# A graph layer and a small network on one core: SyncE counts landed gather chunks in pairs

**Profile.** The page is one execution under the profiler, slowest core; times in us unless marked ns, Lnnn a source line. Parts: engine busy times, 40 slices in busy tenths (PEclk is TensorE's granted clock), DMA queues, the critical chain, the costliest instruction groups (busy, mean ns, idle before and its releaser), DMA issues.

```text
span 1989.1 us, 28775 instructions
## 1 busy us (share of the span) xinstructions
PE 1662.1 (84%) x4076; PEld 700.0 (35%) x4077; DVE 1109.5 (56%) x4080; ACT 603.3 (30%) x1347; POOL 1088.7 (55%) x1099
## 2 busy tenths in 40 slices
PE   7999987888888788888887888788878887887885
PEld 4555533333333333333332333333323332332432
DVE  7566735557665755666657566566523322246444
ACT  7777521212111122121211122112133333343331
POOL 1000036766766766676656667666666666668700
PEclk9999998989898999998979999999899999999886
DMA  6333236656665666665656666666566666664223
GB/s 235 127 128 119 80 116 182 179 160 177 182 173 164 180 178 175 177 179 168 182 154 180 177 179 177 178 175 170 165 180 178 178 173 175 180 174 148 87 99 125
DMA packets 121762, 323.88 MB, mean 163 GB/s; under 512 B 20434, under 2 KB 39154, under 8 KB 121586
## 3 DMA queue, kind: packets, MB, share of 16 engines
q0 software_dynamic: 81920, 268.50, 47.7%
q1 hardware_dynamic: 39666, 53.48, 7.8%
HBM read 288.35 MB, written 33.55 MB: 162 GB/s over the span
## 4 chain that ended last, share of the span: by engine, by line
PE 67%; issue 14%; DVE 8%; SPq 4%; another core or an unknown queue 3%; DVEq 2%; DMA 1%; POOL 1%; ACT 1%; ACTq 1%; POOLq 0%
PE psum L1277 48%; PE psum L1162 11%; PE psum L1347 3%; DVE region L931 2%; SPq L469 2%; PE psum L1151 1%; DVEq L931 1%; SPq L480 1%; DVE region L840 1%; SPq L392 1%; DVE region L826 1%; DVE region L832 1%; POOL region L533 1%; PE psum L1313 1%
## 5 line engine op out<-in xcount | busy, mean ns | idle before, releaser
L1277 PE MATMUL psum<-region 128*128 x2552 | 1260.6, 638 | 270.6 <-issue 148.5
L533 POOL DMA_INDIRECT region<-h_rows,region x1024 | 1024.4, 1000 | 786.9 <-SPq L480 269.6
L1277 PEld LDWEIGHTS psum<-region 128*128 128x128 f32 x2552 | 479.3, 200 | 1005.1 <-issue 1003.1
L931 DVE SCALAR_TENSOR_TENSOR region<-region 128x128 f32 (+1 forms) x1276 | 447.6, 353 | 517.9 <-PE psum L1277 221.3
L690 ACT ACTIVATE x<-psum 128x512 f32<-128x512 f32 x192 | 114.7, 597 | 940.7 <-PE psum L1277 688.8
L1162 PE MATMUL psum<-region 128*128 128x512 f32 x512 | 230.2, 593 | 0.8 <-ACT region L592 0.8
L840 DVE COPY_PREDICATED region<-region 128x256 f32<-128x256 int32 x407 | 179.8, 442 | 1.6 <-DVE region L838 1.5
L673 ACT ACTIVATE psum<-x 128x512 f32<-128x512 f32 x256 | 153.7, 601 | 8.1
L826 DVE TENSOR_TENSOR region<-region 128x128 int32<-128x128 f32 x452 | 129.0, 285 | 24.9 <-ACT region L619 23.4
L834 DVE TENSOR_TENSOR region<-region 128x128 f32<-128x128 f32 x452 | 128.7, 285 | 7.4 <-DVE region L832 5.2
L838 DVE TENSOR_TENSOR region<-region 128x128 f32<-128x128 f32 x452 | 128.9, 285 | 0.0
(11 more groups left out here) (147 smaller groups left out, 648.9 us busy)
## 6 DMA issues: line engine op xcount, KB each, us to landing
x<-in_x SPq DMA_DIRECT2D x16, 1024.0 KB, 5.6
h_rows<-region SPq DMA_DIRECT2D x64, 256.0 KB, 2.0
region<-h_rows,region POOLq DMA_INDIRECT x1024
out<-x SPq DMA_DIRECT2D x4, 2816.0 KB, 10.3
out<-x SPq DMA_DIRECT2D x8, 640.0 KB, 3.4
region<-in_L_gnn_weight SPq DMA_DIRECT2D x1, 1024.0 KB, 5.7
region<-in_src SPq DMA_DIRECT2D x4, 128.0 KB, 2.5
region<-in_dst SPq DMA_DIRECT2D x4, 128.0 KB, 2.3
```

The costliest lines, as they stand in the source:

```text
L533: pool.indirect_dma_start(gathered[:, (c + 1) % RING, :], None, h_dram, bass.IndirectOffsetOnAxis(ap=dst_i[g][:, i:i + 1], axis=0),).then_ ...
L931: dve.scalar_tensor_tensor(spread[:, slot % SR, :], iota_n[:, bass.ds((tile - (g * T + 1)) * P, P)], src_f[g][:, bass.ds(chunk - (g * NC + ...
L1277: pe.matmul(banks[:, bass.ds(pe.snap(tile_wanted) % AGG, 1), :].rearrange("p t f -> p (t f)"), spread[:, slot % SR, :], gathered[:, bass.d ...
```

**Old kernel.**

| what | value |
|---|---|
| time, median of 3 | 1982.37 us |
| profiled execution, its time / its span | 1990.99 us / 1989.1 us |
| TensorE matmul busy | 1662.1 us (84%) |
| VectorE / ScalarE / GpSimd busy | 1109.5 / 603.3 / 1088.7 us |
| matmuls of the gathered chunks (L1277) | 2552 records, 1260.6 us busy, 270.6 us idle before them |
| their first and last start | 282.3 and 1829.9 us |
| gathers (L533) | 1024, 1024.4 us busy |
| granted TensorE clock, mean | 0.935 |

**Computes.**

```python
x = x + _L0_gnn_ref(_layernorm(x, axis=-1), L0_gnn_weight, src, dst, edge_weight)
# _L0_gnn_ref(x, weight, row, col, vals):
h = jnp.einsum('nf,ef->ne', x, weight)
msgs = vals[:, None] * h[col]
out = jax.ops.segment_sum(msgs, row, num_segments=N_NODES)

x = x + _L0_ffn_ref(_layernorm(x, axis=-1)[None], L0_ffn_W, L0_ffn_b)[0]
# _L0_ffn_ref: features read from columns of x, 7 layers of 160 x 160 with relu,
# one result column rounded to a nibble, and a one-hot of it added to x
```

**Modification.** The increment of the count of landed chunks moves to the odd chunks and adds two. The wait for each chunk's gather stays where it was, and so do the free slots' waits and increments.

```diff
             def landed(c):
 
                 sp.wait_ge(s_gat[c % RING], 16 * (c // RING + 1))
-                sp.sem_inc(s_landed, 1)
+                if c % 2:
+                    sp.sem_inc(s_landed, 2)
```

**After the run.** The edit cost 0.98% of the run time.

The changed kernel took 1996.49 us (median of 10 runs, 1989.32 to 2013.21), the kernel before 1980.32 us (10 runs, 1966.56 to 1986.4): a ratio of 1.0098, 95% interval 1.0065 to 1.0131, or 19 us more. Between the medians it is 16 us.

The account below looks back on a forecast made before the run. TensorE was taken to pace the gather-and-sum stage; 34 us of longer waits as upper size, plus a few us for short hiccups, less overlap and clock absorption, was taken as 24 us: 2006 us, range 1984 to 2040.

Parts of the forecast that it names:

- The size of the reserve: Gather-and-sum stage: TensorE's permitted work falls from about two chunks, 2.2 us, to one, 1.11 us, at even chunks.
- 61 waits for the count: TensorE's 75.5 us of waits for SyncE's landed count; about half on the wrong parity, 30 x 1.11 = 34 us upper size.
- the overlap that the prediction named: Gather-and-sum stage: some of the loss overlaps TensorE's waits for VectorE and issue; no separate size given.
- The increments removed: SyncE's loop: 512 semaphore increments of some 0.02 us saved on an engine that mostly waits, worth nothing.
- The rival forecast: SyncE limited by instruction rate in slow stretches; saved instructions shrink waits by 15 us, to about 1967 us; faster: chance 0.09.
- The smooth passes: SyncE's pass from its release to TensorE's next matmul took 0.5 us, so the shorter reserve still suffices in smooth running.
- its waits for something "remote": SyncE's hiccups, 69.1 us in 28 waits; each outlasting the reserve now costs up to one chunk more.
- an absorber of the loss: TensorE's clock: some of the loss is absorbed where it rests and recovers; no separate size given.

Follow-up runs that it names:

- the kernel with one chunk in reserve throughout: The kernel before, increments by one, with SyncE waiting for TensorE's steps of chunk c-1 in place of c-2 (BEHIND = 1): 2009.8 us, ratio 1.0059.

**Why the prediction was right, and where its steps were off.**

**The main cause.** The change cost 1.0% (ratio 1.0098, 1.0065 to 1.0131; 1.0076 when measured again) because it shortened TensorE's reserve of permitted work. SyncE waits for TensorE's steps of an earlier chunk between two landed chunks. By raising the count only at the odd chunk, it publishes each even chunk behind one such wait more. TensorE then held 0.89 steps of work on average when an even chunk was published, against 1.81 before. With pairs kept and that wait moved one chunk further back, so that 1.85 steps were in hand, the kernel took 1982.09 us where the changed kernel took 1997.84 us and the kernel before 1980.26 us. With pairs published at the even chunk, ahead of the wait, the ratio to the kernel before was 0.9983.

**Where TensorE waits.** The prediction said that the count of landed chunks is in truth a reserve set by SyncE's wait for TensorE, not by the gathers. That held: in the kernel after SyncE waits 690.5 us for TensorE's steps and 7.8 us for gathers at the increment. TensorE's idle times that ended when SyncE's increment came, counted from the trace's records, were 100, and all but 2 lie on even chunks.

**The size of the reserve.** It said two chunks, 2.2 us, before and one, 1.11 us, after. Measured in steps of 0.86 us at full clock it was 1.81 (1.6 us) and 0.89 (0.8 us): halved as forecast, from a lower level, because SyncE itself is often late: in the kernel before, where SyncE published an even chunk within 0.3 us of the step that it had waited for, 2.44 steps were in hand on average, and 1.41 elsewhere.

**The sum.** 24 us were forecast and 19 us measured (16 us, 1980.32 to 1996.49, between the medians). The route to 24 us, 61 waits for the count of which half would grow by up to one chunk as they fall on even chunks, was too simple: waits on even chunks rose by 101 us and those on odd chunks fell by 74 us, as a pair published together leaves the odd chunk 2.18 steps in hand. The net of 27 us was the forecast's order of size, but all idle time before steps rose by 3 us only in that pair of traces, since other waits shrank. One of them is TensorE's own: its queue too has register instructions of about 0.7 us, and the idle time beside such ones, where the count was not late, fell from 92 to 68 us. The span of that pair differs by 10.0 us (1989.1 to 1999.1), of which some 6 us are longer busy time of these matmuls (1260.6 to 1266.8) and not waits. So the overlap that the prediction named was most of the sum in that pair, not a small deduction, and that its 24 us came near the 19 us measured is in part luck.

**The increments removed.** It called the 512 saved increments of 0.02 us worth nothing, on an engine that mostly waits. The time bears it out as far as it can be measured: with an unread increment put back at each even chunk, the ratio was 1.0074, against 1.0098 and 1.0076 without. The reason was wrong. SyncE had 495 instructions of over 0.3 us before, 320 us together, and 269 with 170 us after; at about 0.7 us each they are not free. The other runs agree: the kernels with 1024 increments at the landed chunks, unread ones counted in, had 495 to 589 of them, those with 512 had 269 to 335. The rival forecast, that the saving shortens SyncE's slow stretches, saw a real effect, and it was outweighed or off the path.

**The smooth passes.** It said that the short reserve suffices where SyncE runs smoothly. The median even chunk was published 0.58 us before its first step, so that TensorE does not wait there. The idle times of 2 us and more that SyncE's count ended took 40 us in the kernel before and 78 us in the changed one, the shorter ones 94 and 83 us: the rise sits in TensorE's long idle times. What makes SyncE late was only in part what the prediction named, its waits for something "remote" (69.1 us in 28 before). With the unread increment put back they were 24.7 us in 13, and the loss was there all the same (1.0074), as stretches of slow instructions make SyncE late too. One long pause in the kernel after shows the mechanism. SyncE's waits from 739 to 747 us (L481 is there the increment of free slots; us, times, longest us):

```profile
SPq L481 <- remote: 5.6, 1, 5.6
```

and TensorE's pieces there (start us, us; L1278 are the matmuls of the chunks, L932 is VectorE's matrix for them):

```profile
737.16 3.76 PE L1278 MATMUL psum<-region 128*128 x8
746.02 4.43 PE L1278 MATMUL psum<-region 128*128 x5 [5.09 <-DVE region L932]
```

SyncE's pause began at 739.92 us with chunk 297 published and 298 not; TensorE ran its one step of chunk 297 to 740.92 us and then idled 5.09 us. The view names VectorE, whose matrix for the step was ready at 738.91 us; the count came at 745.63 us.

**The clock.** The changed kernel's clock was lower, 0.930 against 0.938 over the runs of one chip, which the forecast had as an absorber of the loss and not as part of it. Part of the loss may be the clock's. In the first pair of profiles TensorE had 224 us at the lower of its two clocks against 195 us, and the busy time of the chunks' matmuls was 6.2 us longer. Among the runs of one kernel on that chip a clock higher by 0.001 went with a time shorter by about 0.8 us; by that estimate the lower clock is worth some 6 of the 17.6 us between the medians there. But the loss does not need a lower clock: with the unread increment put back at each even chunk the clock was 0.937, against 0.934 for the kernel before on its chip, and the kernel took 0.74% more. Nor does the clock part the changed kernel from the same kernel with the wait moved one chunk further back: both had 0.930, and they lie 15.75 us apart. That kernel also has 3.14 steps in hand at an odd chunk, against 1.77 in the kernel before, so that it only equals the kernel before may be a gain by the reserve against a cost of the clock. Why the kernels with pairs at the odd chunks are granted less on that chip stays open.

**What to carry to other kernels.**

When an engine relays a count and waits in between for the consumer, the position of the increment in that loop is the consumer's reserve; batching the increments shortens it by whatever wait stands between the two. Batch at the front of the batch, or move the wait back by as much: both kept the pairs and gave the loss back, and neither was faster than the kernel before by more than the noise (0.9983 and 1.0007). When a wait view's names do not show a loss that the measured time does, look at which items the idle time falls on (here even and odd chunks) and at the relaying engine's own waits.

**What the runs showed of the hardware.**

SyncE's semaphore and register instructions take 17 to 33 ns in the median, but come in stretches where each takes about 0.7 us: 495 of over 0.3 us in the gather stage of the kernel before. VectorE's queue has such ones too (148 of over 0.4 us), and so has TensorE's: 266 of its 3827 register instructions there took over 0.4 us, 0.70 us in the median. ScalarE's had none in 574; GpSimd's has too few to tell. Besides them SyncE has single pauses of 3 us and more, 5.6 us in the one shown, with all that it waits for already there. What sets either off was not tried.

SyncE's load of 16 registers from on-chip memory took 970 ns in the median (64 of them), 61 ns per register. The Trainium skill, in "Runtime: NRT & Kernel Launch", section "Instruction fetch mechanics", gives register loads about 200 ns per register, in bulk too, and the loads that the page describes come from HBM. By that figure 16 would take 3.2 us, as an estimate; for loads from on-chip memory the measurement decides.

More idle time of TensorE went with a higher granted clock in the kernel with one chunk in reserve throughout: 0.943 against 0.934, at 0.59% more time. The times of unchanged code differ by chip: the kernel before took 1980 us on one and 1998.55 us on another, so that only ratios from one chip are compared here.
